# Scaling of the finished attention rows and their squared lengths on ScalarE, the lower bound on GpSimd, and VectorE's finish of a tile pair in two pieces

**Trace summary.** The page is one execution under the profiler, slowest core; times in us unless marked ns, Lnnn a source line. Parts: engine busy times, 40 slices in busy tenths (PEclk is TensorE's granted clock), DMA queues, the critical chain, the costliest instruction groups (busy, mean ns, idle before and its releaser), DMA issues. The chain is left out here.

```text
span 2525.1 us, 35850 instructions
## 1 busy us (share of the span) xinstructions
PE 2374.9 (94%) x12704; PEld 1946.3 (77%) x12704; DVE 2104.3 (83%) x2845; ACT 1556.9 (62%) x1799; POOL 392.9 (16%) x354
## 2 busy tenths in 40 slices
PE   7999999999999999999998689999999599999997
PEld 3444788777788888888877569888888488888886
DVE  6585899999988888888887688888887689999995
ACT  5565677766777766777655356666566366555554
POOL 0000011244200000000265511111111301111111
PEclk9999999999999999999999899999999799999999
DMA  9866799999999989999978634444443444444440
GB/s 377 303 263 267 283 353 355 348 346 356 368 380 377 364 332 342 347 377 377 354 298 307 240 102 143 142 143 143 137 144 125 146 142 143 143 142 144 143 126 13
DMA packets 111506, 627.31 MB, mean 248 GB/s; under 512 B 12832, under 2 KB 15392, under 8 KB 54048
## 3 DMA queue, kind: packets, MB, share of 16 engines
q1 hardware_dynamic: 104304, 610.31, 66.6%
q0 software_dynamic: 4992, 14.69, 1.7%
q10 hardware_dynamic: 2096, 0.79, 0.1%
HBM read 615.25 MB, written 10.49 MB: 248 GB/s over the span
## 5 line engine op out<-in xcount | busy, mean ns | idle before, releaser
L579 DVE TENSOR_TENSOR low_ring<-raw_ring,high_ring 128x2048 fp32r<-128x2048 f32 x384 | 874.4, 2290 | 139.8 <-ACT high_ring L986 135.4
L986 ACT ACTIVATE high_ring<-raw_ring 128x2048 fp32r<-128x2048 f32 x384 | 734.9, 1916 | 262.4 <-PE psum L429 253.1
L427 PE MATMUL psum<-high_ring,xs 128*128 128x512 f32 x1536 | 612.4, 399 | 34.4 <-DVE low_ring L579 34.4
L429 PE MATMUL psum<-high_ring,xs 128*128 128x512 f32 x1536 | 602.6, 392 | 0.0
L428 PE MATMUL psum<-low_ring,xs 128*128 128x512 f32 x1536 | 602.5, 392 | 0.0
L1085 ACT ACTIVATE pt_h<-psum 128x512 fp32r<-128x512 f32 x512 | 295.1, 597 | 351.1 <-PE psum L536 342.5
L494 PE MATMUL psum<-pt_h,xs 128*128 128x256 f32 x2048 | 423.1, 290 | 5.4 <-DVE pt_l L914 4.9
L914 DVE TENSOR_TENSOR pt_l<-psum,pt_h 128x512 fp32r<-128x512 f32 x512 | 341.6, 688 | 94.0 <-ACT pt_h L1085 91.8
L427 PEld LDWEIGHTS psum<-high_ring,xs 128*128 128x128 f32 x1536 | 290.8, 189 | 105.9 <-DVE low_ring L579 37.8
L494 PEld LDWEIGHTS psum<-pt_h,xs 128*128 128x128 f32 x2048 | 334.4, 190 | 21.1 <-DVE pt_l L914 17.6
L429 PEld LDWEIGHTS psum<-high_ring,xs 128*128 128x128 f32 x1536 | 290.6, 189 | 61.7
(11 more groups left out here) (126 smaller groups left out, 2075.5 us busy)
## 6 DMA issues: line engine op xcount, KB each, us to landing
raw_ring<-in_adj_t_dram SPq DMA_DIRECT2D x384, 1024.0 KB, 4.9
ring<-in_adj_dram SPq DMA_DIRECT2D x256, 512.0 KB, 3.6
ring<-in_adj_dram SPq DMA_DIRECT2D x32, 2048.0 KB, 8.5
x_d<-ys POOLq DMA_DIRECT2D x16, 256.0 KB, 5.9
xr<-x_d POOLq DMA_DIRECT2D x8, 256.0 KB, 4.0
h_d<-hy POOLq DMA_DIRECT2D x16, 128.0 KB, 2.8
hk_d<-hk POOLq DMA_DIRECT2D x16, 128.0 KB, 3.2
xt<-hk_d SPq DMA_DIRECT2D x4, 512.0 KB, 5.7
```

Source lines behind the costliest of these rows:

```text
L427: nc.tensor.matmul(o, x_high, high[:, j, :], start=(u == 0), stop=False)
L429: last = nc.tensor.matmul(o, x_low, high[:, j, :], start=False, stop=(u == NT - 1))
L579: nc.vector.tensor_tensor(flat(low_tile(T)), raw_tile(T), flat(high_tile(T)).bitcast(fp32), ALU.subtract).then_inc(low_made, 1)
L986: nc.scalar.activation(flat(high_tile(T)), raw_tile(T), ACT.Copy).then_inc(high_made, 1)
```

**Old kernel.**

- median of 3 runs: 2528.64 us (2526.72 to 2531.63)
- profiled execution, its own time: 2526.64 us
- its span in the trace: 2525.1 us
- granted TensorE clock, mean: 0.982 of full speed
- PE busy: 2374.9 us, 94%
- VectorE busy: 2104.3 us, 83%
- ScalarE busy: 1556.9 us, 62%
- GpSimd busy: 392.9 us, 16%
- chain that ended last: PE 24%, DVE 8%, issue 4%, DMA 2%, ACT 2%, POOL 1%

**Computes.**

```python
def _agnn(x, a, beta):
    x_norm = x / jnp.clip(jnp.linalg.norm(x, axis=-1, keepdims=True), EPS, None)
    scores = beta[0] * (x_norm @ x_norm.T)
    scores = jnp.where(a > 0, scores, NEG_INF)
    attn = jax.nn.softmax(scores, axis=-1)
    return attn @ x

def _leaky(h):
    return jnp.where(h > 0, h, LEAKY_ALPHA * h)
...
h = _leaky(_agnn(x, a, beta1))
h = _leaky(_agnn(h, a, beta2))
x = _layernorm(x + h)
```

**Modification.**

- ScalarE scales the two tiles' rows out of PSUM by the reciprocal (two ACTIVATE of 128x128, ahead of its high part of group 4), where VectorE did.
- In layer 0 ScalarE also squares the leaky rows and sums them (two ACTIVATE with an accumulator, ahead of its high part of group 6), where VectorE did; the lower bound of the sums goes to GpSimd.
- VectorE keeps the sums and the reciprocal at the end of quarter 1, and does the rest of the finish, from the leaky step on, at the end of quarter 2.

```diff
-        H_STEPS = (3, 6)
+        H_STEPS = (1, 5)
 ...
         @block.vector
-                def finish_rows(g, tt):
+                def finish_sums(g, tt):
                     G = g * 2 + (tt // 2 - 2)
                     steps = Steps(ve, h_done, G * H_STEPS[layer] + h_base)
                     wait_apart(ve, ot_ready, G + (G0 + 2))
                     steps.inc(nc.vector.tensor_reduce(out=rsum[:, :], in_=esum[:, bass.ds(G * 2, 2), :],
                                                       axis=AX.X, op=ALU.add))
                     steps.wait()
-                    steps.inc(nc.vector.reciprocal(rsum[:, :], rsum[:, :]))
-                    steps.wait()
-                    for t in range(2):
-                        last = nc.vector.tensor_scalar(hr[:, t, :], psum[:, 7, t * D:(t + 1) * D],
-                                                       rsum[:, t:t + 1], None, ALU.mult)
-                    last.then_inc(h_ready, 1)
-                    ve.wait_ge(h_ready, G + (G0 + 1))
+                    nc.vector.reciprocal(rsum[:, :], rsum[:, :]).then_inc(rsum_ready, 1)
+                    return steps
+
+                def finish_rows(g, tt, steps):
+                    G = g * 2 + (tt // 2 - 2)
+                    wait_apart(ve, h_ready, G + (G0 + 1))
                     if layer == 0:
                         ve.wait_ge(hy_free, G + 1)
                         nc.vector.scalar_tensor_tensor(hy[:, :, :], hr[:, :, :], LEAK, hr[:, :, :],
                                                        ALU.mult, ALU.max).then_inc(hs_ready, 1)
-                        ve.wait_ge(hs_ready, G + 1)
-                        for t in range(2):
-                            last = nc.vector.tensor_tensor_reduce(out=hr[:, t, :], in0=hy[:, t, :], in1=hy[:, t, :],
-                                                                  scale=1.0, scalar=0.0, op0=ALU.mult, op1=ALU.add,
-                                                                  accum_out=ss[:, t:t + 1])
-                        steps.inc(last)
-                        steps.wait()
-                        nc.vector.tensor_scalar(ss[:, 0:2], ss[:, 0:2], NORM_MIN2, None, ALU.max)\
-                          .then_inc(hss_ready, 1)
 ...
                         if ends and tt % 2 and q == 1:
-                            finish_rows(g, tt)
+                            steps = finish_sums(g, tt)
+                        if ends and tt % 2 and q == 2:
+                            finish_rows(g, tt, steps)
 ...
         @block.scalar
+                def finish_scale(g, tt):
+                    G = g * 2 + (tt // 2 - 2)
+                    wait_apart(act, rsum_ready, G + (G0 + 1))
+                    for t in range(2):
+                        last = nc.scalar.activation(hr[:, t, :], psum[:, 7, t * D:(t + 1) * D], ACT.Copy,
+                                                    scale=rsum[:, t:t + 1])
+                    last.then_inc(h_ready, 1)
+
+                def finish_squares(g, tt):
+                    G = g * 2 + (tt // 2 - 2)
+                    wait_apart(act, hs_ready, G + 1)
+                    for t in range(2):
+                        last = nc.scalar.activation(hr[:, t, :], hy[:, t, :], ACT.Square,
+                                                    accum_out=ss[:, t:t + 1])
+                    last.then_inc(hss_ready, 1)
 ...
+                        if ends and tt % 2 and w == 4:
+                            finish_scale(g, tt)
+                        if ends and tt % 2 and w == 6 and layer == 0:
+                            finish_squares(g, tt)
 ...
         @block.gpsimd
-                        pool.wait_ge(hss_ready, G + 1)
+                        wait_apart(pool, hss_ready, G + 1)
+                        nc.gpsimd.tensor_scalar(ss[:, 0:2], ss[:, 0:2], NORM_MIN2, None, ALU.max)\
+                          .then_inc(hss_held, 1)
+                        pool.wait_ge(hss_held, G + 1)
                         nc.gpsimd.tensor_tensor(rn[:, 0:2], ss[:, 0:2], mhalf[:, 0:2], ALU.pow).then_inc(hrn_ready, 1)
```

More of the change, by code:

```diff
@@ L227, in build_gnn_stack @@
         h_done = sem("h_done")
+        rsum_ready = sem("rsum_ready")
         h_ready = sem("h_ready")
@@ L230, in build_gnn_stack @@
         hss_ready = sem("hss_ready")
+        hss_held = sem("hss_held")
         hrn_ready = sem("hrn_ready")
```

**Effect.** Change in run time: -1.1%.

The changed kernel takes 2502.16 us, the median of 4 runs (2499.98 to 2502.98), against 2527.68 us before (2526.15 to 2531.63). The ratio is 0.9891, with a 95% interval from 0.9877 to 0.9905: about 1.1%, or 25.5 us, faster.

The account below looks back on a forecast made before the run. It took TensorE's 27.3 us of waits for VectorE's low parts as the bound on the gain: 18 to 19 back, less 1 to 2 for the change of layers, gives 17 us, 2512 us, between 2502 and 2528.

Parts of the forecast that it names:

- Where TensorE waits: In attention, TensorE's waits for VectorE's low parts, 15.0 us in layer 0 and 12.3 in layer 1, bound the gain.
- That the work fits behind quarter 2: VectorE's moved rest of the finish is shorter in both layers, and a slack in the next step takes it up.
- waits might return in layer 1: Residual and moments stay on VectorE there, so some waiting may return; with late queries, the third not won back.
- late queries: TensorE's waits for late queries stay; with returning waits they are the part of 27.3 us beyond the 18 to 19 back.
- the change of layers: The last pair's chain grows about 1 us, by one GpSimd operation (up to 0.74 us) and two ScalarE squares; 1 to 2 deducted.
- The way to a slower kernel: ScalarE, stalled, hands over groups 4 and 6 late; TensorE loses about 1 us net in each of 32 pairs: 2550 us; slower 0.10.
- the high part of group 6: On ScalarE, squares wait for the leaky step, so it comes no earlier than before, just in time for the next step's transposes.

**Why the prediction was right in its mechanism and too small in its size.**

The main cause of the measured 25.5 us (2527.68 to 2502.16 us, ratio 0.9891 [0.9877, 0.9905]): before, VectorE's finish of a pair stood between its low parts of groups 3 and 4 of the transposed probabilities, and TensorE, which is busy nearly all the time there, waited behind 27 of the 32 finishes. Now only sums and reciprocal stand there, the rest of the finish is shorter and stands behind group 5, and these 27 waits are gone: TensorE's transposes wait 8.6 us in the whole span for VectorE's low parts, where they waited 30.8.

- **Where TensorE waits**: it was said that these waits bound the gain and that the one in front of the transposes of group 6 would vanish. Right as to the place: in the pair compared, the wait before them was 1.38 us and is none. As a bound, their idle time leaves out what a wait costs beyond it (the first of the terms below).
- **That the work fits behind quarter 2**: right, and the runs show both parts of it. With the finish in two pieces and all its work still on VectorE the ratio was 0.9935 [0.9918, 0.9952], more than half of the gain; what is missing is a new, shorter wait before the next step's first transposes (0.37 us in a pair of layer 1, 0.79 us in one of layer 0). With the work moved and VectorE's rest left behind quarter 1 it was only 0.9978 [0.9969, 0.9988]. With the scaling on ScalarE and the squares back on VectorE it was 0.9891 [0.9875, 0.9908], all of the gain: beside the two pieces it is the scaling that makes the piece behind quarter 2 fit, and the squares add nothing that can be measured.
- **The terms that were mis-sized**: the sum gave back 18 to 19 of 27.3 us of waits in the two stretches looked at, since waits might return in layer 1 and late queries would stay, less 1 to 2 us for the change of layers: 17 us, 2512 us, with 2502 as the fast end; 0.9891 of the 2528.64 us known then is 2501.1, just below it. Four things made it too small.
  - The largest was put at nothing. The sum counted TensorE's idle time alone, but a wait also ends the overlap of TensorE's work before and behind it. From the first scores of layer 0 on TensorE is busy 5.3 us less (985.98 to 980.64 us). That is about 0.2 us for each of the 27 waits that are gone, an estimate; no run separates this from other causes.
  - In the same stretches 20.7 us came back (27.3 to 6.6). No wait returned in layer 1 (12.3 to 1.7), and late queries were not what stayed: 0.66 us belongs to one of them, the other 5.9 us lie where a layer begins or ends.
  - Outside the stretches another 1.5 us came back (3.5 to 2.0), one wait behind the finish of the last pair but one.
  - The change of layers cost only about 0.4 us: from the last pair's first transposes to those of its normalized rows it took 5.24 us before and 5.59 after, and from there to the first scores of layer 1 13.84 and 13.90. The bound on GpSimd takes 0.24 us, a third of the 0.74 us of the power that stood for its price, and the two squares on ScalarE are not on this path: with the squares alone back on VectorE it took 5.59 us as well.

  Together: 22.2 us of waits and 5.3 us of busy time, less 1.6 us by which TensorE's other idle time grew (the 0.4 us among them), are the 25.9 us from the first scores on. The untouched layers ahead of them took 1.5 us longer in the execution with the profile, which leaves the 24.4 us between the two spans.
- **The way to a slower kernel**, ScalarE stalled and late with groups 4 and 6: the stalls are there, 28.2 us for the reciprocal and 12.0 us for the leaky step over 32 and 16 pairs, but they lie in time in which ScalarE had waited for TensorE (351.1 us of such idle time in front of its high parts before, 260.5 after). They hold up nothing: the high part of group 6 comes later behind its transposes, as was said (1.91 us from start to start in one pair, 0.69 in one of before), and no wait of TensorE stands behind a finish any more. The price named for this way does not follow from its words: 1 us net in each of 32 pairs is 32 us, 2561 us and not 2550.

The Trainium skill's page "ScalarE: Activation LUTs" advises, in "Rules for kernel authors", to do mul and max on VectorE, not ScalarE, as up to about three times faster per element, a figure that it gives for bf16. For this fp32 tile the trace shows no difference in length: two 128x128 scalings out of PSUM took 0.61 us on VectorE and 0.62 us on ScalarE. That ScalarE was the right place for them followed from which engine TensorE waits for.

The same page says, in "Table sets: the hidden batching unit", that cheap functions, of which it names relu, copy, identity and abs, are in every table set. It does not name Square there. The trace agrees for copy, and shows that Square needs no load of its own either: with copy beside Exp there was one table load of 1283 ns in the program before, and with Square added there is still one.

**What to carry to other kernels.**

When the engine that sets the time waits for a helper once per period, look first at what the helper does between the two results that are waited for, and move it behind the last result that is needed soon; that alone gave more than half of this gain. Then measure the room in the new place, up to the next result that is wanted, and move to another engine only what does not fit: the scaling (0.6 us against at most 0.2 us of room in layer 1) was worth it, the squares were not. An engine that hands work to another in the middle of its own sequence, and needs it back at once, can lose more than it saves (here 0.89 us of idle time for 0.61 us of work). And count a wait of the engine that sets the time with what it costs beyond the idle time.

**What the runs showed of the hardware.**

A group of four 128x128 transposes that had to wait took 0.66 us, 0.60 without a wait; a run of eight took 1.25 to 1.26 and 1.04 us. The 0.66 us also stood where only the load of the weights had waited (0.34 us, in the run with the squares back on VectorE). A wait costs TensorE more than its idle time: transposes with 1.38 us of idle time ahead of them started 1.66 us after the start of the multiplication before them (1814.45 to 1816.11 us, in the kernel before), and 0.13 us after it where they did not wait (1807.97 to 1808.10 us, in the changed kernel), a difference of 1.53 us. A GpSimd lower bound on 128x2 numbers took 0.24 us, the power on the same tile 0.72 us. From the end of VectorE's reciprocal to the start of ScalarE's scaling it took about 0.1 us (1805.80 to 1805.91 us).
